# Zero products in the prologue and among the first scores, a later spread of the maxima's lead, and a reordered first fetch

## The chip, the cores and the metric

The kernel runs on one core of a Trainium2 chip. The metric is the time of one execution on the device in microseconds (us); a time quoted for a version is the median over several executions.

## What is computed

A layer of cross-attention, then a mixture-of-experts feed-forward layer, each with a residual and with a layer norm (no learned scale) ahead of it. Eight batches of 512 queries and 512 context rows, width 256, 16 heads of 16; 8 experts with hidden width 512, two chosen for each token.

```python
q = split_heads(layernorm(x) @ wq.T + bq); k = split_heads(ctx @ wk.T + bk); v = split_heads(ctx @ wv.T + bv)
x = x + softmax(q @ k.T * 16 ** -0.5) @ v  (heads joined) @ wo.T + bo
z = layernorm(x)
p = softmax((z @ Wg + bg) / 5.0); the two largest of the 8, divided by their sum, are the gates
x = x + sum over the two experts of gate * (gelu(z @ W1[e] + b1[e]) @ W2[e] + b2[e])
```

## The kernel before, in words

All engines are programmed by hand, each with its own list of instructions in order; semaphores tie them together. Attention comes first (about 530 us), then 71 tiles of 128 tokens go through the experts.

**Attention.** The 16 heads of a batch are four groups of four (`NG`), so there are 32 groups u = 0 to 31 over the eight batches. A group has eight steps p (`NP`): four key tiles or query tiles by two pairs of heads. Each score matrix is made twice. `score` (line 1489) makes query-by-key scores, of which VectorE (DVE) takes the negative row maximum (`reduce_max`, line 1070). When the eight maxima of a group are there, TensorE (PE) turns them with a transposition called MT (line 1529), ScalarE (ACT) copies the result to `mT`, and SyncE (SP) writes it as one more row into the stacked queries `q_st` (`put_max`, line 476). Then `score_t` (line 1502) makes key-by-query scores with the maximum already subtracted; ACT takes the exponential (line 1004), and `pv` (line 1515) multiplies it with the values. Queries and keys are split into high and low parts, stored to DRAM (`store_parts`, line 467) and fetched back in a stacked layout (`load_stack`, line 450); row 48 of each half of `k_st` is all ones (line 661).

**The ring.** `score` and `score_t` share three PSUM buffers (`RINGS`), taken in the fixed order of `ring_order` (line 173). An operation may start when the one three places ahead in that order has been read: by DVE's maximum for a score, by ACT's exponential for a transposed score (`slot`, line 1479). In a step PE does, in order, the transposed score, the scores that `ahead(u, p)` names (line 166), a `pv` in the steps 2, 4, 6 and, for the group before, 0, and then the pieces that `units` gives (line 132): MT of the next group, and the transpositions and projections of the batches around it (CT, XT, K, Q, V; tables in lines 35 to 48).

**The lead.** `EARLY` (line 152) names 12 scores made before the main loop: all eight of group 0 and four of group 1. From then on the scores of group u + 2 are made beside the transposed scores of group u. The 12 scores in between (rest of group 1, all of group 2) are made in group 0: two in each of the steps 0 to 3, one in each of the steps 4 to 7. MT(u + 1) stands in step 0 of group u, and in step 2 where u is 0.

**Prologue.** PE begins with six products of zeros (`WARM`, line 1613, on `xgT`, set to zero at line 1377), then does ten pieces for batch 0 and for the values (`PROLOGUE`, line 150), the last of them V1, then `EARLY`. DVE sets all of `k_st` to zero (line 1379), takes the layer norm's sums of batch 0 (`ln`), applies it (`apply_first`, line 1099; it waits for a power taken by GpSimd, POOL), splits the first keys (`split_first`, line 1246), does the sums of batch 1, and splits the queries. SP's list is in lines 650 to 677: inputs, a wait for the zeroed tiles (`ones_set`, line 658), the rows of ones, `load_x(1)`, the keys' store, the queries' store, the loads of stack 0 (keys, then queries), of stack 1, and so on.

**SP's body** (line 579) is a fixed list for each batch; an entry that waits holds all behind it. For batch 0 it runs: `put_max(0, 1)`, the keys' and the queries' stores for batch 1, `put_max(0, 2)`, `load_stack(1, 0)`, `put_o(0)`, two more stores, `put_max(0, 3)`, `load_stack(1, 1)`, `put_o(1)`, `put_recip(0, 0)`. `put_o` (line 483) stores a group's output and sends its denominators to `den`. DVE inverts them (`reciprocals`, line 1105) in step 4 of group 2 (line 1357), behind that step's maximum and ahead of the next one's, when the denominators of groups 0 and 1 have both landed.

```python
def slot(n):                                  # line 1479
    if n >= RINGS:
        kind, u, p = ORDER[n - RINGS]
        pe.wait_ge(exp_done if kind == "ST" else max_free, NP * u + p + 1)
...
if (g, p) == (2, 4):                          # line 1357, DVE
    reciprocals(i, 0)
```

## Time and profile before

| | us |
|---|---|
| median of 3 executions | 814.66 (814.49 to 865.75) |
| the profiled execution | 813.99 |
| its span, first to last instruction | 812.3 |
| PE busy in it | 760.8 (94%) |
| DVE busy | 611.5 (75%) |
| ACT busy | 462.9 (57%) |
| POOL busy | 393.7 (48%) |

All times below are counted from the start of the span. A fp32 product runs as two passes, so an instruction of the program appears as two matrix instructions there. A wait is written in brackets behind an instruction: how long its engine stood idle just before it, and what ended that.

### The profile page before, as it was taken

What the parts mean: (1) busy time and instruction counts of PE and PEld (TensorE: products, weight loads), DVE (VectorE), ACT (ScalarE), POOL (GpSimd) and SP (SyncE); (2) the same over time, 40 slices, a digit from 0 to 9 for tenths busy, and PEclk for the clock granted to TensorE, in tenths of its full rate; (3) what the DMA queues carried; (4) which work ended last, traced back from release to release, by engine and by line L of the source; (5) the groups of instructions that cost most, each with busy time, mean ns of one, the idle gap of its engine ahead of it and who ended that gap; (6) DMA issues with size and microseconds to landing.
All of it is one profiled execution on the core that took longest, in us unless ns stands there. A gap on an engine that the chain in (4) does not pass through costs nothing.

```text
span 812.3 us, 16357 instructions
## 1 busy us (share of the span) xinstructions
PE 760.8 (94%) x4698; PEld 456.6 (56%) x4698; DVE 611.5 (75%) x1123; ACT 462.9 (57%) x679; POOL 393.7 (48%) x354
## 2 busy tenths in 40 slices
PE   8599999999999999999999988769999989999995
PEld 4243434444444444444444433239989879999994
DVE  6786678788788789779778788637786887777774
ACT  3057767766767766766776765744345434444441
POOL 6406134638628728718725613343344455444444
PEclk9679999999999999999999999969999999999998
DMA  6866666657757767747657568775445456444441
GB/s 215 211 157 203 175 188 211 203 188 230 227 180 236 227 177 249 201 153 265 192 160 274 165 167 300 246 263 99 72 93 80 78 127 117 69 79 76 74 69 12
DMA packets 93740, 136.24 MB, mean 168 GB/s; under 512 B 15464, under 2 KB 53320, under 8 KB 93272
## 3 DMA queue, kind: packets, MB, share of 16 engines
q1 hardware_dynamic: 79144, 116.80, 48.2%
q0 software_dynamic: 13296, 17.09, 11.9%
q10 hardware_dynamic: 1216, 1.31, 0.5%
q8 instruction: 43, 0.70, 0.4%
q14 instruction: 41, 0.34, 0.2%
HBM read 71.25 MB, written 64.04 MB: 167 GB/s over the span
## 4 chain that ended last, share of the span: by engine, by line
PE 79%; DVE 7%; ACT 5%; issue 3%; DMA 3%; POOL 2%; SPq 0%; DVEq 0%; POOLq 0%; ACTq 0%
PE ps_pv L1524 13%; PE ring L1648 12%; PE ring L1666 12%; PE ring L1511 10%; PE ps_x L1552 7%; PE ring L1498 7%; PE ps_x L1570 4%; DVE negm L1076 4%; PE ring L1657 4%; PE ps_x L1562 3%; ACT probs L1004 3%; PE ps_x L1542 3%; PE ps_x L1579 2%; PE ps_pv L1639 2%; POOL xs_dram L781 1%
## 5 line engine op out<-in xcount | busy, mean ns | idle before, releaser
L1076 DVE TENSOR_REDUCE negm<-ring 128x2 f32<-128x1024 f32 x256 | 310.1, 1221 | 76.9 <-PE ring L1498 74.9
L1004 ACT ACTIVATE probs<-ring 128x1024 f32<-128x1024 f32 x256 | 260.6, 1024 | 83.7 <-PE ring L1511 82.9
L890 POOL DMA_INDIRECT out<-y_sb,xs x71 | 110.3, 1553 | 141.9 <-DMA out<-y_sb,xs 84.5
L1524 PE MATMUL ps_pv<-probs,v_aug 128*32 128x512 f32 x1024 | 139.8, 618 | 6.9 <-ACT probs L1004 6.9
L1511 PE MATMUL ring<-q_st,k_st 64*128 64x512 f32 x512 | 128.0, 499 | 6.2 <-DVE negm L1076 6.2
L1498 PE MATMUL ring<-k_st,q_st 64*128 64x512 f32 x512 | 110.2, 431 | 12.2 <-ACT probs L1004 5.2
L1511 PEld LDWEIGHTS ring<-q_st,k_st 64*128 64x128 f32 x512 | 48.4, 187 | 104.8 <-issue 72.5
L1038 ACT CAST xsT_hi<-ps_pv 128x256 fp32r<-128x256 f32 x71 | 26.4, 372 | 133.3 <-PE ps_pv L1639 133.3
L781 POOL DMA_INDIRECT xs_dram<-xg,rows x64 | 64.3, 1005 | 50.8 <-DVEq L1244 31.9
L1666 PE MATMUL ring<-w_hi,hT_hi 128*128 x284 | 85.3, 300 | 0.1
L1666 PE MATMUL ring<-w_lo,hT_hi 128*128 x284 | 80.1, 282 | 0.0
L1666 PE MATMUL ring<-w_hi,hT_lo 128*128 x284 | 79.6, 280 | 0.0
L1412 DVE TENSOR_TENSOR h_pre<-ring,b_sb 128x512 f32<-128x512 f32 x71 | 48.9, 689 | 26.9 <-PE ring L1648 24.3
L1498 PEld LDWEIGHTS ring<-k_st,q_st 64*128 64x128 f32 x512 | 50.7, 195 | 27.6 <-DVE negm L1076 8.8
L1648 PE MATMUL ring<-w_hi,xsT_hi 128*128 x142 | 59.3, 418 | 7.0 <-DVE xsT_lo L1400 6.8
L821 POOL CAST qk_hi<-qk 128x512 fp32r<-128x512 f32 x28 | 17.1, 610 | 91.0 <-ACT qk L942 60.4
L837 POOL TENSOR_TENSOR v_aug<-v_flat,bv_sb 128x256 f32<-128x256 f32 x32 | 22.8, 729 | 78.5 <-PE ps_pv L1524 68.6
L1648 PE MATMUL ring<-w_hi,xsT_lo 128*128 x142 | 56.9, 401 | 0.0
L1648 PE MATMUL ring<-w_lo,xsT_hi 128*128 x142 | 56.7, 399 | 0.0
L1666 PEld LDWEIGHTS ring<-w_hi,hT_hi 128*128 128x128 f32 x284 | 53.6, 189 | 0.2 <-issue 0.2
L1666 PEld LDWEIGHTS ring<-w_lo,hT_hi 128*128 128x128 f32 x284 | 53.6, 189 | 0.0
L1666 PEld LDWEIGHTS ring<-w_hi,hT_lo 128*128 128x128 f32 x284 | 53.5, 188 | 0.0
(195 smaller groups left out, 1226.0 us busy)
## 6 DMA issues: line engine op xcount, KB each, us to landing
k_st<-k_dram SPq DMA_DIRECT2D x64, 192.0 KB
q_st<-q_dram SPq DMA_DIRECT2D x64, 192.0 KB
xs<-xs_dram SPq DMA_DIRECT2D x71, 132.5 KB, 2.4
k_dram<-qk_hi SPq DMA_DIRECT2D x32, 256.0 KB
q_dram<-qk_hi SPq DMA_DIRECT2D x32, 256.0 KB
o_dram<-oT SPq DMA_DIRECT2D x32, 256.0 KB, 4.0
w_dram<-w_sb SPq DMA_DIRECT2D x12, 512.0 KB, 3.9
w_hi<-w_dram SPq DMA_DIRECT2D x11, 512.0 KB, 7.7
```

Source lines behind the costliest of these rows:

```text
L781: pool.indirect_dma_start(out=xs_dram, out_offset=bass.IndirectOffsetOnAxis(ap=rows[:, k, t:t + 1], axis=0), in_=xg[:, t, :], in_offset=No ...
L890: pool.indirect_dma_start(out=out, out_offset=bass.IndirectOffsetOnAxis(ap=xs[j % AHEAD][:, TOKEN:TOKEN + 1].bitcast(I32), axis=0), in_=y_ ...
L1004: nc.scalar.activation(probs[:, kt, 2 * jp:2 * jp + 2, :], ring[PLACE["ST", u, p] % RINGS][:], ACT.Exp).then_inc(exp_done, 1)
L1076: nc.vector.tensor_reduce(negm[:, v % 2, :, jp, kt], ring[PLACE["MX", v, p] % RINGS][:], AX.X, ALU.max, negate=True).then_inc(max_free, 1)
L1412: v.tensor_tensor(h_pre[:, j % 2, :], ps_h[j % 2], b1_sb[:, bass.ds(e, 1), :].rearrange("p o h -> p (o h)"), ALU.add).then_inc(f_h_out, 1)
L1498: mm = nc.tensor.matmul(ps[:, h, :], q_st[lo:lo + HALF, 2 * g + jp, kt * P:(kt + 1) * P], k_st[lo:lo + HALF, 2 * g + jp, :], start=True, s ...
L1511: mm = nc.tensor.matmul(ps[:, h, :], k_st[lo:lo + HALF, 2 * g + jp, kt * P:(kt + 1) * P], q_st[lo:lo + HALF, 2 * g + jp, :], start=True, s ...
L1524: mm = nc.tensor.matmul(ps_pv[2 * DH * j:2 * DH * (j + 1), :], v_aug[:, kt, HPG * g + j, :], probs[:, kt, j, :], start=(kt == 0), stop=(kt ...
L1552: mm = nc.tensor.matmul(ps[:, half], w[:, c, f * P:(f + 1) * P], act_t[:, c, half], start=(c == 0), stop=(c == DC - 1))
L1570: mm = nc.tensor.matmul(ps[:, (t % 2) * D:(t % 2 + 1) * D], numT[:, c, t * P:(t + 1) * P], wo_sb[:, c, :], start=(c == 0), stop=(c == DC - 1))
L1648: mm = nc.tensor.matmul(ps_h[j % 2], x[:, j % 2, c, :], w[:, bass.ds(e, 1), c, :].rearrange("p o h -> p (o h)"), start=(n == 0), stop=(n = ...
L1666: mm = nc.tensor.matmul(ps_y[j % 2][:, 0:D], h[:, j % 2, c, :], w[:, bass.ds(e, 1), c, :].rearrange("p o d -> p (o d)"), start=(n == 0), s ...
```

## The change

- `ahead` and `units`: the scores between `EARLY` and the steady lead of two groups are spread over three groups. Group 0 makes one score in each step (eight instead of twelve); groups 1 and 2 make two in the steps 0 and 2 and one in the others (ten instead of eight). From group 3 on all is as before. MT(1) moves from step 2 to step 5 of group 0, MT(2) from step 0 to step 4 of group 1, MT(3) from step 0 to step 2 of group 2.
- PE, behind the prologue: three products of zeros, 128 by 512, once the projection K1a has been read. Then, behind each early score from the fourth on, a product of zeros of 384 columns (`IDLE`) into `ps_pv`, and two of 512 columns ahead of MT(0).
- DVE, prologue: `k_st` is set to zero in two pieces, the quarter of the first group behind the sums of batch 0, the rest behind `apply_first`, and so ahead of the first keys' split.
- SP, prologue: `load_x(1)` ahead of the wait for the zeroed tiles, which now counts one more; the load of the first keys' stack ahead of the first queries' store.
- SP, batch 0: `load_stack(1, 0)` ahead of `put_max(0, 2)`. In the other batches nothing moves.

```diff
--- before.py
+++ after.py
@@ -132,7 +132,7 @@
 def units(i, g, p):
 
     u, out = NG * i + g, []
-    if p == (2 if u == 0 else 0) and u + 1 < G:
+    if p == {0: 5, 1: 4, 2: 2}.get(u, 0) and u + 1 < G:
         out.append(("MT", u + 1))
     last = i == B - 1
     if last and (g, p) in LAST_COUNT:
@@ -151,6 +151,7 @@
 
 EARLY = [(0, p) for p in range(NP)] + [(1, p) for p in range(NP // 2)]
 WARM = 6
+IDLE = 3 * P
 
 
 def times(name, b):
@@ -165,9 +166,12 @@
 
 def ahead(u, p):
 
-    if u == 0:
-        rest = [(1, q) for q in range(NP // 2, NP)] + [(2, q) for q in range(NP)]
-        return rest[2 * p:2 * p + 2] if p < NP // 2 else rest[p + NP // 2:p + NP // 2 + 1]
+    if u < 3:
+
+        first = NP * (u + 1) + NP // 2 + (0, 0, 2)[u]
+        n = first + p + (0 if u == 0 else (p > 0) + (p > 2))
+        many = 2 if u > 0 and p in (0, 2) else 1
+        return [divmod(k, NP) for k in range(n, n + many)]
     return [(u + 2, p)] if u + 2 < G else []
 
 
@@ -447,12 +451,12 @@
                     sp.wait_ge(full["CT1"], b)
                 sp.dma_start(kv[:], kv_tiles[:, b * NT:(b + 1) * NT, :]).then_inc(kv_in, 16)
 
-            def load_stack(b, g):
+            def load_stack(b, g, kinds="KQ"):
                 if b > 0:
 
                     sp.wait_ge(st_full, NP * (NG * (b - 1) + g + 1))
                     sp.wait_ge(max_full, NP * (NG * (b - 1) + g + 1))
-                for dst, src, stored in ((k_st, k_dram, k_stored), (q_st, q_dram, q_stored)):
+                for dst, src, stored in [{"K": (k_st, k_dram, k_stored), "Q": (q_st, q_dram, q_stored)}[kind] for kind in kinds]:
                     sp.wait_ge(stored, 16 * PARTS * (2 * b + g // 2 + 1))
                     settle(sp, passed_sp)
                     for h in range(2):
@@ -600,10 +604,12 @@
                 if not more:
                     for e in (0, 1, 2):
                         load_w1_hi(e)
+                if i == 0:
+                    load_stack(i + 1, 0)
                 put_max(i, 2)
-                if more:
+                if 0 < i < B - 1:
                     load_stack(i + 1, 0)
-                else:
+                if not more:
                     for e in (3, 4):
                         load_w1_hi(e)
                 put_o(NG * i)
@@ -655,14 +661,15 @@
             sp.dma_start(wg_sb[:], wg.rearrange("(c p) e -> p c e", p=P)).then_inc(weights_in, 16)
             for dst, src in ((bg_sb, bg), (bv_sb, bv), (bo_sb, bo)):
                 sp.dma_start(dst[:], src.partition_broadcast(P)).then_inc(weights_in, 16)
-            sp.wait_ge(ones_set, 4)
+            load_x(1)
+            sp.wait_ge(ones_set, 5)
             for h in range(2):
                 row = HALF * h + ROW_M
                 sp.dma_start(k_st[row:row + 1, :, :].bitcast(F32), oT[0:1, 0, :].unsqueeze(1).to_broadcast([1, H // 2, S])).then_inc(ones_in, 16)
-            load_x(1)
             store_parts("K", 0, 0)
+            load_stack(0, 0, "K")
             store_parts("Q", 0, 0)
-            load_stack(0, 0)
+            load_stack(0, 0, "Q")
             load_stack(0, 1)
             load_kv(1)
             store_parts("Q", 0, 1)
@@ -1376,10 +1383,11 @@
 
             nc.vector.memset(xgT[:, 0, :], 0.0).then_inc(warm_set, 1)
             nc.vector.memset(step[:], 0.0)
-            nc.vector.memset(k_st[:].bitcast(F32), 0.0).then_inc(ones_set, 1)
             for part in ("stats0", "stats1", "sums"):
                 ln(part, 0)
+            nc.vector.memset(k_st[:, 0:2, :].bitcast(F32), 0.0).then_inc(ones_set, 1)
             apply_first()
+            nc.vector.memset(k_st[:, 2:, :].bitcast(F32), 0.0).then_inc(ones_set, 1)
             split_first("K", 0)
             for part in ("stats0", "stats1", "sums"):
                 ln(part, 1)
@@ -1618,9 +1626,18 @@
                 if name == "V0":
                     pe.wait_ge(weights_in, 16 * 6)
                 misc(name, 0)
-            for v, p in EARLY:
+
+            pe.wait_ge(done["K1a"], 1)
+            for n in range(3):
+                nc.tensor.matmul(ring[2][:, 1, :], xgT[:, 0, 0:P], xgT[:, 0, :], start=True, stop=True)
+            pe.wait_ge(done["V1"], 1)
+            for n, (v, p) in enumerate(EARLY):
                 score(v, p)
+                if n >= RINGS:
+                    nc.tensor.matmul(ps_pv[:, 0:IDLE], xgT[:, 0, 0:P], xgT[:, 0, 0:IDLE], start=True, stop=True)
                 if (v, p) == (0, NP - 1):
+                    for k in range(2):
+                        nc.tensor.matmul(ps_pv[:], xgT[:, 0, 0:P], xgT[:, 0, :], start=True, stop=True)
                     misc("MT", 0)
             pe.wait_ge(ones_in, 32)
             for i in range(B):
```

## Rows read from the trace of the kernel before

**Rows 1.** The page: granted clock in 40 slices; the chain's shares by engine.

```profile
PEclk9679999999999999999999999969999999999998
...
PE 79%; DVE 7%; ACT 5%; issue 3%; DMA 3%; POOL 2%; SPq 0%; DVEq 0%; POOLq 0%; ACTq 0%
```

**Rows 2.** Windows: stretch, length, PE, PEld, DVE, ACT, POOL busy; PEclk, DMA, GB/s.

```profile
24.50:25.00 0.50, 0.00 (x0) 0.00 (x0) 0.00 (x0) 0.00 (x0) 0.50 (x1) 0.92 1.07 168
...
48.50:49.00 0.50, 0.50 (x8) 0.00 (x0) 0.50 (x2) 0.00 (x0) 0.00 (x0) 0.68 0.04 13
```

**Rows 3.** Timeline, PE's opening products: start, us, what; PEld is weight loads.

```profile
1.52 6.85 PE L1613 MATMUL ring<-xgT 128*128 128x512 f32 x12 [1.52 <-DVE xgT L1377]
...
6.92 0.19 PEld L1613 LDWEIGHTS ring<-xgT 128*128 128x128 f32 x1 [0.24 <-issue]
...
7.35 0.19 PEld L1613 LDWEIGHTS ring<-xgT 128*128 128x128 f32 x1 [0.24 <-issue]
```

**Rows 4.** Timeline of PE, last prologue piece to group 1.

```profile
20.86 1.89 PE L1562 MATMUL ps_pv<-wv_sb,kvT 128*128 128x256 f32 x8
26.13 1.65 PE L1498 MATMUL ring<-k_st,q_st 64*128 64x512 f32 x6 [3.38 <-DMA q_st<-q_dram]
...
39.90 0.79 PE L1511 MATMUL ring<-q_st,k_st 64*128 64x512 f32 x2 [0.43 <-DVE negm L1076]
...
49.83 0.66 PE L1542 MATMUL ps_x<-ident,kv 128*128 128x128 f32 x4 [0.34 <-ACT mT L948]
50.42 0.51 PE L1511 MATMUL ring<-q_st,k_st 64*128 64x512 f32 x2
...
60.55 0.50 PE L1511 MATMUL ring<-q_st,k_st 64*128 64x512 f32 x2
```

**Rows 5.** Timeline of DVE: first eight maxima, and the first reciprocals.

```profile
26.97 9.14 DVE L1076 TENSOR_REDUCE negm<-ring 128x2 f32<-128x1024 f32 x8 [3.14 <-PE ring L1498]
...
85.91 0.35 DVE L1108 RECIPROCAL den<-den 128x32 f32<-128x32 f32 x1 [0.39 <-DMA den<-oT]
```

**Rows 6.** Chain of work in group 0 at full clock: start, us, what.

```profile
53.12 1.00 PE ps_pv L1524 x8
...
54.70 0.43 PE ring L1511 x2
55.13 0.23 PE ring L1498 x2
55.38 1.13 PE ps_x L1552 x4
```

**Rows 7.** Timeline of DVE in the prologue.

```profile
2.28 3.47 DVE L1379 MEMSET k_st<- 128x4096 f32 x1 [0.80 <-issue]
...
8.98 2.85 DVE L1102 TENSOR_SCALAR xn<-x_all,mv,rstd 128x256 f32<-128x256 f32 x4 [1.24 <-POOL rstd L736]
...
12.84 0.43 DVE L1252 CAST qk_hi<-qk 128x512 fp32r<-128x512 f32 x1 [1.01 <-ACT qk L942]
```

**Rows 8.** View of the tile x_all, first 12 us: its two loads.

```profile
DMA to landing us min/median/max: 4.7/5.8/6.9
```

**Rows 9.** Timeline of SP in the prologue: start and duration of DMA issues.

```profile
5.79 1.56 SPq L661 DMA_DIRECT2D k_st<-oT  x2
...
14.09 0.33 SPq L473 DMA_DIRECT2D k_dram<-qk_hi  x1
...
17.87 0.80 SPq L473 DMA_DIRECT2D q_dram<-qk_hi  x2
...
21.37 0.78 SPq L459 DMA_DIRECT2D q_st<-q_dram  x2
```

**Rows 10.** Windows: the microsecond behind the keys' store.

```profile
17.00:18.00 1.00, 1.00 (x4) 0.52 (x3) 0.74 (x2) 0.13 (x1) 0.89 (x2) 1.00 0.00 0
```

**Rows 11.** Timeline of SP in group 2.

```profile
78.66 0.55 SPq L480 DMA_DIRECT2D q_st<-mT  x1
...
82.23 0.60 SPq L492 DMA_DIRECT2D den<-oT  x1
```

## Prediction, made before the changed kernel ran

> **What bounds the kernel now.** I began with the page's slices and its chain. The chain is 79% PE, and the granted clock is 0.9 or more in all but three of the 40 slices of 20.3 us: the second, the third, and one near the end of attention [rows 1]. The change touches only the first two of these. Narrow windows give the edges. The clock fell from 1.0 (2.4 GHz) to 0.5 (1.2 GHz) inside the stretch 24.5 to 25.0: its mean of 0.92 puts the fall at about 24.9. In 48.5 to 49.0 the mean of 0.68 puts the return at about 48.8 [rows 2]. The timeline of PE tells what it did: the last piece of the prologue ends at 20.86 + 1.89 = 22.75, then PE waits for the queries' fetch until 26.13 [rows 4]. So the clock fell some 2.2 us into a wait for a DMA, and stayed low for 23.9 us, through all early scores and the first three steps of group 0. It came back once PE had work without waits.
>
> Three stretches follow. From 0 to 26.13 the chain runs over DVE's split, SP's stores and the fetches. From 26.13 to the first transposed score at 39.90 (13.77 us) DVE sets the pace: eight maxima take 9.14, so 1.14 each [rows 5]. Group 0 takes 60.55 - 39.90 = 20.65, of which the steps 0 to 2, mostly at half clock, are 50.42 - 39.90 = 10.5, and the steps 3 to 7, at full clock, 10.1 [rows 4]. From there PE bounds the work for most of the span, so what the first 60 us gain or lose is carried to the end.
>
> **The start of the early scores, 1.1 us later.** The inputs land 4.7 us after an issue at the earliest [rows 8], so x of batch 0, issued at 0.8 us (an estimate from the start of the list), is there at about 5.5. DVE's zeroing of `k_st` ended at 2.28 + 3.47 = 5.75 [rows 7]. Taking it out of the way therefore starts the sums 0.1 to 0.25 earlier, not 3.5. The zeroing costs 3.47/4096 elements. Its first quarter (0.87) fits into the 1.24 that DVE waits for POOL [rows 7]: nothing. The other three quarters, 2.6 us, stand behind `apply_first`, which ended at 8.98 + 2.85 = 11.83 and will end near 11.7: done at 14.3. The first keys' split started at 12.84 [rows 7] and let SP's store go at 14.09 [rows 9], so it now ends near 14.3 + 1.25 = 15.55. SP's rows of ones, 1.56 of issue that were over at 7.35 [rows 9], now start only at 14.35 and end at 15.9. The keys' store goes at 15.95 instead of 14.09, 1.9 late.
>
> The store's data were through at 17.0, since nothing moved in 17.0 to 18.0 [rows 10]: 2.9 after its first issue. So the keys' fetch is issued at about 18.95 and takes SP some 0.9, and the queries' store goes at 19.95 instead of 17.87. The queries' split has by then been done for about 1 us. From store to fetch it was 21.37 - 17.87 = 3.5 [rows 9], so the queries' fetch goes at 23.45. It took 26.13 - 21.37 = 4.76 to the first score [rows 4, 9], with an equal amount of keys ahead of it in the queue. Between the whole 4.76 and half of it lies my 3.7: now the keys are out of the way. The first score comes at 27.2, 1.1 later than before, with bounds at 25.9 and 28.2. `load_x(1)` issued earlier is hidden: the sums of batch 1 now wait for DVE.
>
> **The early scores, 0.55 us longer.** The three products behind the prologue run beside that wait. The opening products are zeros too, and their last passes come 0.43 apart [rows 3], so 512 columns in two passes cost 0.86. Three run from 22.8 to 25.5. The wait left is 1.7 us; before, the clock fell 2.2 into its wait. I take it to stay at 1.0, by a small margin.
>
> At full clock a pair of scores in a stream costs 0.23 [rows 6] and a zero product of 384 columns 2 x 0.32. A projection block of four passes of 256 columns, 0.86 by that rate, took 1.13 behind a score [rows 6], so I add 0.2 for the change of operands: 1.1 a loop, against DVE's 1.14 a maximum. So up to MT(0) DVE stays the bound: 0.45 to the first maximum (it was 0.84 [rows 4, 5]), then 9.14. The two wide products before MT(0) fall into a wait for the last two maxima (2 x 1.14 against 1.7) and cost nothing. Behind MT(0) (0.3) the four scores of group 1 are PE's: 4 x 1.1 before the first transposed score, which DVE alone would have let go 1.1 earlier. Sum: 0.45 + 9.14 + 0.3 + 4.4 = 14.3, against 13.77. If PE were not held, 13.0.
>
> **Group 0, 5.65 us shorter.** The steps 3 to 7 are kept at 10.1, plus 0.2 for MT(1). The steps 0 to 2 now hold three pairs of both kinds (3 x 0.66), one `pv` of 1.0 [rows 6] and two transpositions (2 x 0.6 [rows 4]): 4.2, plus some 0.5 for a score that waits for an exponential. 15.0 instead of 20.65. Here the smaller lead counts: with two scores in each step DVE would need at least 2 x 1.14 for a step and be the bound.
>
> **Groups 1 and 2, 2.0 us longer.** Two more scores each are 2 x 2 x 0.23 = 0.9. In group 2, which has no projections in its first steps, the fourth score in a row waits for a maximum: 0.3, an estimate from 1.2 of DVE against the 1.0 `pv` beside it. The rest is SP's queue. MT(3) moves two steps back, at 10.1/5 = 2.0 a step [rows 4] nearly 4 us, and `put_max(0, 3)`, issued at 78.66 [rows 11], waits for it, by about 3.4 after what it already stood behind. Behind it stand `load_stack(1, 1)` and `put_o(1)`, whose denominators were issued at 82.23 [rows 11]. DVE already waited 0.39 for them at 85.91 [rows 5]: no slack. So DVE will stand still for about 3.2 in step 4. With three buffers and a projection of 1.9 in step 5 PE feels only the end of that: I take 0.8, between 0 and 3.2. `put_max(0, 2)`, now behind `load_stack(1, 0)`, goes about 4 us later; it too may land late, but beside a wait for the last exponential of group 1: nothing. The first denominators, 3.6 us from issue to landing here, bound that at 0.6. From group 3 on nothing has moved.
>
> **The sum.** +1.1 + 0.55 - 5.65 + 2.0 = -2.0 us. The profiled execution took 813.99 (span 812.3 and 1.7 around it), so it becomes 812.0; the median shown is 0.67 above that execution. I forecast 812.4, 2.0 under 814.4, which lies between the two. The ends: with the start 0.2 early, the early scores at 13.0, group 0 at 14.5 without a wait and only the 0.9 of the extra scores, -0.2 - 0.8 - 6.15 + 0.9 = -6.3, which gives 808.1. With the start 2.0 late, the early scores at 14.5, group 0 at 16 and the 3.2 wholly on the path, 2.0 + 0.7 - 4.65 + 4.4 = +2.5, which gives 816.9.
>
> **Rivals.** (a) The late parts are hidden after all: the early scores start no later and DVE's wait is covered. For it: PE has three buffers, and the keys leave the queue. Against: the zeroing stands in front of the split. -2.0 - 1.1 - 0.8 gives 810.5; with the ends above, down to 808.
>
> (b) DVE's wait for the denominators is all on the path: 3.2 - 0.8 = 2.4 more, 814.8. For it: no slack in [rows 5]; against: three buffers.
>
> (c) The zero products can't load their weights beside the scores. In the opening products loads of 0.19 ran within passes 0.43 apart [rows 3], which speaks against it, but there both were of one shape. Four loads of 0.19 in the open make a loop 0.87 + 0.76 = 1.6. The five loops before MT(0) are mostly covered by the buffers; the four behind it cost 4 x 0.5, and some 0.4 stays of the others: 814.8. The Trainium skill ("TensorE: Matmul & The Clock Gate", The mechanism, in its part on packing small matmuls) says that a weight load overlaps running products only when their row groups differ; a product on all 128 rows shares some with each score. By that rule this case would hold, and the opening products disagree.
>
> (d) Slower than before: the clock falls in the wait behind the three products, and the zero products then hold PE at the low level. It decides when the fetch lands so late that this wait is as long as the one in which the clock fell before, after about 27.7. At 1.2 GHz a loop is 2.2 against 1.14: five loops put MT(0) 5.3 late, the four behind it cost 4.4 more, together 9.7 over my sum: 822. Against: PE then works without a gap, and that is when the clock came back at 48.8; if it does within two or three loops, the buffers hide nearly all of it and the forecast stands.
>
> (e) The change doesn't hold the clock: it falls in the first steps of group 0, where PE waits for DVE and for exponentials. Seven us of group 0 at half clock would cost 3.5: 815.9.
>
> **How the numbers follow.** Forecast 0.52 (own range 810.5 to 814.7), (a) 0.16, (b) 0.10, (c) 0.06, (d) 0.05, (e) 0.08, something else 0.03. 808 to 817 takes in all but (d), the unknown, and the outer part of each. A measurement of this kernel tells about 2%, 16 us, from no change. Faster by that would need nearly three times group 0's gain: 0.02. Slower by it needs (d) over a longer stretch than worked out: 0.02. Within it: 0.96.
>
> **What would show it.** Clock 1.0 from 20 to 60 us; the first early score at 27.2, the first transposed score near 41.5; group 0 at 15 us; DVE waiting about 3 us for denominators in group 2, and PE less than 1 us of that. It is wrong if the early scores start before 26, if loops take over 1.3, or if groups 1 and 2 lose more than 4 us.

## The result, and the profile of the changed kernel

The changed kernel takes 825.98 us (median), the kernel before, timed beside it, 816.57. The ratio, over those executions of each that are not in a slower state, is 1.0105, with a 95% interval of 1.0078 to 1.0132: about 1% slower. The forecast was 812.4 with a range of 808 to 817, so the time lies above the range and on the other side of "before". It is still within 2%. The profiled execution took 821.28 (span 819.6, 7.3 more than before), and the stages below are read from it. The page, its line of granted clock and its chain by engine:

```profile
PEclk9799999999999999999999999969999999999998
...
PE 71%; DVE 8%; DMA 7%; ACT 5%; issue 5%; POOL 2%; SPq 1%; DVEq 0%; POOLq 0%; ACTq 0%
```

Against [rows 1] the third slice has gained the full clock and the second has not. PE has lost 8 points of the chain; DMA has gained 4, and issue 2. Windows (stretch, length, busy time of PE, PEld, DVE, ACT, POOL; PEclk, DMA share, GB/s) give the edges of the low clock:

```profile
30.00:32.00 2.00, 0.95 (x6) 0.56 (x6) 2.00 (x2) 0.00 (x0) 2.00 (x2) 0.88 0.96 254
32.00:34.00 2.00, 1.12 (x3) 0.68 (x4) 2.00 (x3) 0.00 (x0) 1.90 (x1) 0.50 0.99 247
...
40.00:42.00 2.00, 2.00 (x6) 0.61 (x6) 1.23 (x1) 0.00 (x0) 0.00 (x0) 0.56 0.00 0
```

A mean of 0.88 over 2 us puts the fall from 1.0 (2.4 GHz) to 0.5 (1.2 GHz) at about 31.5, one of 0.56 the return at about 41.75: 10.2 us at half clock, where [rows 2] have 23.9. The timeline of PE over the same time:

```profile
24.18 2.74 PE L1632 MATMUL ring<-xgT 128*128 128x512 f32 x6
30.08 0.95 PE L1506 MATMUL ring<-k_st,q_st 64*128 64x512 f32 x6 [3.16 <-issue]
32.88 0.79 PE L1506 MATMUL ring<-k_st,q_st 64*128 64x512 f32 x2 [1.85 <-DVE negm L1083]
33.61 1.65 PE L1637 MATMUL ps_pv<-xgT 128*128 128x384 f32 x2
35.18 0.79 PE L1506 MATMUL ring<-k_st,q_st 64*128 64x512 f32 x2
...
41.96 0.49 PE L1506 MATMUL ring<-k_st,q_st 64*128 64x512 f32 x2
...
50.12 0.50 PE L1519 MATMUL ring<-q_st,k_st 64*128 64x512 f32 x2
...
60.91 1.13 PE L1560 MATMUL ps_x<-kvT,wk_sb 128*128 128x256 f32 x4 [0.77 <-ACT mT L955]
...
66.09 0.50 PE L1519 MATMUL ring<-q_st,k_st 64*128 64x512 f32 x2
```

The three zero products end at 26.92, and the first score goes at 30.08, not 27.2. It waits for the queries' fetch, issued at 26.07; the row names no releaser, but in [rows 4] the same wait ended with that fetch. Three scores still run at full clock, PE stands 1.85 for DVE's first maximum, and in that wait the clock falls. From 32.88 PE shows no gap: a score and its zero product repeat every 2.30 (35.18 - 32.88) at half clock. DVE's maximum is no longer the pace. DVE's timeline shows the late zeroing, and a last split of queries ahead of the first maximum that takes 2.74 where its like took 0.69:

```profile
12.42 2.62 DVE L1390 MEMSET k_st<- 128x3072 f32 x1 [0.59 <-issue]
...
15.36 0.69 DVE L1261 TENSOR_TENSOR qk_lo<-qk,qk_hi 128x512 fp32r<-128x512 f32 x1
...
28.96 2.74 DVE L1261 TENSOR_TENSOR qk_lo<-qk,qk_hi 128x512 fp32r<-128x512 f32 x1
31.62 4.60 DVE L1083 TENSOR_REDUCE negm<-ring 128x2 f32<-128x1024 f32 x4
```

Against [rows 4, 5], the stages from the same starts (us):

| | before | after | difference | forecast |
|---|---|---|---|---|
| first early score | 26.13 | 30.08 | +3.95 | +1.1 |
| early scores, to the first transposed score | 13.77 | 20.04 | +6.27 | +0.55 |
| group 0 | 20.65 | 15.97 | -4.68 | -5.65 |
| groups 1 and 2 | 30.12 | 32.06 | +1.94 | +2.0 |
| start of group 3 | 90.67 | 98.15 | +7.48 | -2.0 |
| span | 812.3 | 819.6 | +7.3 | -2.0 |

All of the loss stands at the start of group 3. It is in the first two stages. Group 0 fell short of its term by 1.0, and groups 1 and 2 came out at theirs.

### The profile page after: what moved, and what is told of

Read it like the earlier page. It is cut to its first block, busy times and chain, and to the rows that moved or that the text cites. A ratio compares the mean times of both kernels' runs of the same rounds, so it can differ in the third digit from the quotient of the medians.

```text
span 819.6 us, 16415 instructions
## 1 busy us (share of the span) xinstructions
PE 769.8 (94%) x4726; PEld 460.2 (56%) x4726; DVE 615.7 (75%) x1124; ACT 463.1 (57%) x679; POOL 394.3 (48%) x354
## 4 chain that ended last, share of the span: by engine, by line
PE 71%; DVE 8%; DMA 7%; ACT 5%; issue 5%; POOL 2%; SPq 1%; DVEq 0%; POOLq 0%; ACTq 0%
PE ps_pv L1532 13%; PE ring L1519 10%; PE ring L1665 9%; PE ring L1683 9%; PE ring L1506 7%; PE ps_x L1560 7%; DMA out<-y_sb,xs 4%; PE ps_x L1578 4%; ACT probs L1011 3%; PE ps_x L1570 3%; PE ring L1674 3%; PE ps_x L1550 2%; DVE negm L1083 2%; PE ps_x L1587 2%; PE ps_pv L1656 1%
## 5 line engine op out<-in xcount | busy, mean ns | idle before, releaser
L1532 PE MATMUL ps_pv<-probs,v_aug 128*32 128x512 f32 x1024 | 137.5, 609 | 5.7 <-ACT probs L1011 5.7
L1506 PE MATMUL ring<-k_st,q_st 64*128 64x512 f32 x512 | 107.2, 417 | 11.1 <-ACT probs L1011 5.5
```

What stands on the lines that cost most here:

```text
L1506: mm = nc.tensor.matmul(ps[:, h, :], q_st[lo:lo + HALF, 2 * g + jp, kt * P:(kt + 1) * P], k_st[lo:lo + HALF, 2 * g + jp, :], start=True, s ...
L1532: mm = nc.tensor.matmul(ps_pv[2 * DH * j:2 * DH * (j + 1), :], v_aug[:, kt, HPG * g + j, :], probs[:, kt, j, :], start=(kt == 0), stop=(kt ...
```

## The experiments

Each one's diff is against the changed kernel unless it says otherwise. None leaves out a part of the computation; the zero products are work beside it. The table is read from the starts in PE's timelines, each of one profiled execution: how long the six opening products of zeros took, the end of V1, the first early score S, the time from it to the first transposed score, and groups 0 to 2. The ratio is to the kernel before, timed beside each, and is taken as in the result, so it can differ a little from that of the medians.

| | opening | V1 ends | S | early scores | g0 | g1 | g2 | ratio [95%] |
|---|---|---|---|---|---|---|---|---|
| before | 6.85 | 22.75 | 26.13 | 13.77 | 20.65 | 14.55 | 15.57 | |
| after | 8.44 | 24.35 | 30.08 | 20.04 | 15.97 | 15.28 | 16.78 | 1.0105 [1.0078, 1.0132] |
| e1 no early zeros | 7.29 | 23.19 | 29.93 | 16.86 | 18.56 | 15.28 | 17.16 | 1.0085 [1.0058, 1.0112] |
| e2 old prologue | 8.17 | 24.07 | 26.69 | 15.10 | 15.97 | 15.29 | 17.53 | 0.9998 [0.9975, 1.0021] |
| e3 seven products | 8.28 | 24.19 | 30.14 | 17.44 | 15.96 | 15.29 | 17.08 | 1.0105 [1.0067, 1.0142] |
| e4 old lead | 6.81 | 22.71 | 30.37 | 20.92 | 19.23 | 14.55 | 15.58 | 1.0089 [1.0060, 1.0119] |
| e5 e2, later reciprocals | 8.19 | 24.10 | 27.08 | 15.11 | 15.96 | 15.30 | 16.52 | 0.9969 [0.9948, 0.9990] |
| e6 old memset | 6.82 | 22.73 | 27.03 | 21.05 | 15.96 | 15.30 | 17.50 | 1.0059 [1.0028, 1.0089] |
| e7 old fetch | 7.18 | 23.09 | 27.02 | 18.15 | 15.97 | 15.29 | 17.98 | 1.0039 [1.0009, 1.0069] |
| e8 POOL waits | 7.36 | 23.27 | 30.24 | 21.84 | 15.96 | 15.28 | 17.89 | 1.0090 [1.0055, 1.0125] |
| e9 e5, zeros to MT(0) only | 7.31 | 23.22 | 26.57 | 17.67 | 18.19 | 15.30 | 16.50 | 1.0022 [1.0003, 1.0042] |
| e10 e5, no zeros | 7.59 | 23.50 | 26.68 | 13.77 | 18.62 | 15.28 | 16.51 | 1.0014 [0.9993, 1.0034] |
| e11 before, with the zeros | 7.83 | 23.74 | 27.07 | 15.11 | 18.21 | 14.55 | 15.57 | 0.9977 [0.9953, 1.0001] |
| e12 e9, four products | 8.33 | 24.23 | 27.59 | 13.08 | 19.19 | 15.30 | 16.49 | 1.0010 [0.9990, 1.0030] |

In every row V1 ends 15.9 later than the opening products are long, so its scatter over 1.6 us is theirs, whatever the edit. With the old prologue S moves with it: 26.13 to 27.59 in seven rows, with a mean of 26.83. With the new one it does not: 29.93 to 30.37 in five rows, with a mean of 30.15. "Before" has one of the shortest openings, so of the +3.95 some 3.3 is what the new prologue usually costs.

### The prologue

**e2**: the prologue of before on DVE and SP, the zero products and the spread lead kept.

```diff
-            load_x(1)
-            sp.wait_ge(ones_set, 5)
+            sp.wait_ge(ones_set, 4)
...
+            load_x(1)
             store_parts("K", 0, 0)
-            load_stack(0, 0, "K")
             store_parts("Q", 0, 0)
-            load_stack(0, 0, "Q")
+            load_stack(0, 0)
...
+            nc.vector.memset(k_st[:].bitcast(F32), 0.0).then_inc(ones_set, 1)
             for part in ("stats0", "stats1", "sums"):
                 ln(part, 0)
-            nc.vector.memset(k_st[:, 0:2, :].bitcast(F32), 0.0).then_inc(ones_set, 1)
             apply_first()
-            nc.vector.memset(k_st[:, 2:, :].bitcast(F32), 0.0).then_inc(ones_set, 1)
```

> The changed kernel with the prologue of before on DVE and SP (k_st zeroed in one piece ahead of the sums, load_x(1) behind the rows of ones, keys and queries of stack 0 fetched behind both stores); zero products and spread lead stay. Theory A with a late fetch as its trigger: first early score back at 26 to 27, three products cover the wait, clock stays at 1.0, first early to first transposed score 14 to 15 us, group 0 15 to 16, groups 1 and 2 2 us longer than before; total 2 to 4 us below the kernel before, so some 11 to 13 below the changed one. Theory B': the products hold PE whatever the fetch does: first score at 26, stretch still 18 to 20, total 3 to 5 us below the changed kernel and still above the one before. Theory C: total at least 5 us above the kernel before.

Measured: 817.49, ratio 0.9998. Its timeline of PE:

```profile
23.91 2.74 PE L1630 MATMUL ring<-xgT 128*128 128x512 f32 x6
26.69 0.97 PE L1504 MATMUL ring<-k_st,q_st 64*128 64x512 f32 x6
28.50 0.50 PE L1504 MATMUL ring<-k_st,q_st 64*128 64x512 f32 x2 [0.85 <-DVE negm L1082]
28.93 0.91 PE L1635 MATMUL ps_pv<-xgT 128*128 128x384 f32 x2
29.78 0.50 PE L1504 MATMUL ring<-k_st,q_st 64*128 64x512 f32 x2
```

The products fill the wait, the clock is 1.00 in all windows from 24 to 58, and a loop takes 1.27 to 1.28 (29.78 - 28.50). So the loss of the change is its prologue: 825.98 - 817.49 = 8.5 us between the medians, and 0.0107 between the ratios. The gain over before that the old prologue should have laid open is not there yet.

**e6** puts the zeroing back into one piece ahead of the sums; **e7** puts the keys' fetch back behind the queries' store. Each undoes one of the two prologue edits.

```diff
# e6
-            sp.wait_ge(ones_set, 5)
+            sp.wait_ge(ones_set, 4)
...
+            nc.vector.memset(k_st[:].bitcast(F32), 0.0).then_inc(ones_set, 1)
             for part in ("stats0", "stats1", "sums"):
                 ln(part, 0)
-            nc.vector.memset(k_st[:, 0:2, :].bitcast(F32), 0.0).then_inc(ones_set, 1)
             apply_first()
-            nc.vector.memset(k_st[:, 2:, :].bitcast(F32), 0.0).then_inc(ones_set, 1)
# e7
             store_parts("K", 0, 0)
-            load_stack(0, 0, "K")
             store_parts("Q", 0, 0)
-            load_stack(0, 0, "Q")
+            load_stack(0, 0)
```

> The changed kernel with k_st zeroed in one piece ahead of the sums again; the earlier load_x(1), the keys' fetch ahead of the queries' store, zero products and lead stay. Theory M (the moved zeroing holds the first keys' split, and with it the rows of ones on SP): the keys' store goes at 14 to 15.5 instead of 16.8, first early score at 27.5 to 28.5 instead of 30.1. Theory F (the keys' fetch ahead of the queries' store is the larger part): first score at 29 or later. The rest by the clock: if it falls in the wait, 17 to 20 us to the first transposed score, else 15. Total 2 to 8 us below the changed kernel.

> The changed kernel with the first keys fetched behind the queries' store again; the zeroing in two pieces, zero products and lead stay. Theory M: keys' store still at 16.8, first early score at 28.5 to 29.5 instead of 30.1. Theory F: first score at 28 or earlier. Total 0 to 5 us below the changed kernel.

Measured: 820.87 and 820.3, with S at 27.03 and 27.02. SP's list in the changed kernel, then in e6 and in e7:

```profile
15.07 1.55 SPq L668 DMA_DIRECT2D k_st<-oT  x2
16.76 0.35 SPq L477 DMA_DIRECT2D k_dram<-qk_hi  x1
...
20.40 0.80 SPq L463 DMA_DIRECT2D k_st<-k_dram  x2
21.31 0.83 SPq L477 DMA_DIRECT2D q_dram<-qk_hi  x2
...
26.07 0.79 SPq L463 DMA_DIRECT2D q_st<-q_dram  x2
```

```profile
14.07 0.34 SPq L477 DMA_DIRECT2D k_dram<-qk_hi  x1
...
17.42 0.80 SPq L463 DMA_DIRECT2D k_st<-k_dram  x2
18.33 0.83 SPq L477 DMA_DIRECT2D q_dram<-qk_hi  x2
...
23.07 0.79 SPq L463 DMA_DIRECT2D q_st<-q_dram  x2
```

```profile
16.82 0.35 SPq L477 DMA_DIRECT2D k_dram<-qk_hi  x1
...
19.33 0.80 SPq L477 DMA_DIRECT2D q_dram<-qk_hi  x2
...
22.84 0.78 SPq L463 DMA_DIRECT2D q_st<-q_dram  x2
```

Against [rows 9], the late zeroing alone (e7) puts the keys' store 2.7 back but the queries' only 1.46, and 3.51 pass from that to their fetch, as before. The early fetch alone (e6) puts the queries' store 0.46 back, and then 4.74 pass to their fetch. With both, the wait for the keys to be stored (20.40 - 16.76 = 3.64) begins 2.7 later and has the queries' store behind it: 3.4 late, and 4.76 more to the fetch. Each edit alone costs 0.9 of S against the profile of before, the two together 3.95. The 0.9 lies within the scatter of the old prologue's rows; the 3 us from one edit to both does not.

Both still lose more than this 0.9, by the clock: PE's timeline in e7, where the three products ended at 25.66:

```profile
27.02 0.96 PE L1505 MATMUL ring<-k_st,q_st 64*128 64x512 f32 x6 [1.36 <-issue]
28.84 0.68 PE L1505 MATMUL ring<-k_st,q_st 64*128 64x512 f32 x2 [0.87 <-DVE negm L1082]
...
31.03 0.79 PE L1505 MATMUL ring<-k_st,q_st 64*128 64x512 f32 x2
```

Waits of 1.36 and 0.87 were enough: the clock falls at 29.0, the next loop takes 2.19 (28.84 to 31.03), and the clock is back at 35.8. In e6, with 1.73 and 0.86, the clock was low from 28.3 to 41.9.

### The wait behind the products, and DVE

**e1** keeps the three products behind the prologue and leaves out those among the early scores; **e3** makes seven of the three.

```diff
# e1
                 score(v, p)
-                if n >= RINGS:
-                    nc.tensor.matmul(ps_pv[:, 0:IDLE], xgT[:, 0, 0:P], xgT[:, 0, 0:IDLE], start=True, stop=True)
                 if (v, p) == (0, NP - 1):
-                    for k in range(2):
-                        nc.tensor.matmul(ps_pv[:], xgT[:, 0, 0:P], xgT[:, 0, :], start=True, stop=True)
# e3
-            for n in range(3):
+            for n in range(7):
```

> The changed kernel without the zero products among the early scores (both the 384-column ones and the two wide ones); the three behind the prologue, the new prologue and the spread lead stay. Theory A (the early zero products at half clock hold PE; in the profile the stretch from the first early score to the first transposed score is 20.0 us against 13.8 before): this stretch falls back to 13.5 to 14.5, the first score stays near 30, the clock stays low through group 0, which takes 17 to 21 us; the total falls by 1 to 5 us below the changed kernel, but stays 2 us or more above the one before. Theory B (the late fetch is the loss and the products only fill a wait): the stretch stays over 17, total unchanged within 1 us. Theory C (the spread lead is the loss): total unchanged within 1 us, group 0 still 16.

> The changed kernel with seven zero products behind the prologue instead of three, so that they end near the landing of the fetch. Theory A: the clock no longer falls, first score unchanged near 29 to 30, stretch to the first transposed score 14 to 15 instead of 20, group 0 15 to 16; total 5 to 6 us below the changed kernel, about 2 to 4 above the one before (late fetch 3 to 4, groups 1 and 2 2, less group 0's 5 us, plus noise). Theory B' (the loops are too long even at full clock): the clock stays at 1.0 and the stretch stays over 17. Theory C: total unchanged within 2 us.

Measured: 824.9 and 823.7. In e3 PE has no gap ahead of the first score, but it stands 1.64 for the first maximum. The clock held until 34.6 and was back at 38.0: early scores 17.44 for 20.04. But S stays at 30.14, and the scores are still 2.3 longer than at full clock in e2. Group 3 starts 2.2 earlier than in the changed kernel, which the ratio, with its interval of 1.0067 to 1.0142, does not show. In e1 the early scores took 16.86, more than the 13.77 of before, with no zero product in them. The reason stands on DVE and POOL, whose timelines in e1 are:

```profile
26.15 6.00 DVE L1259 CAST qk_hi<-qk 128x512 fp32r<-128x512 f32 x1 [6.76 <-DMA q_dram<-qk_lo]
32.19 0.69 DVE L1261 TENSOR_TENSOR qk_lo<-qk,qk_hi 128x512 fp32r<-128x512 f32 x1
...
33.86 9.14 DVE L1083 TENSOR_REDUCE negm<-ring 128x2 f32<-128x1024 f32 x8
```

```profile
27.22 4.65 POOL L819 TENSOR_TENSOR x_all<-x_all,bo_sb 128x1024 f32<-128x1024 f32 x2
```

A cast that takes 0.43 in [rows 7] takes 6.00 and ends 0.28 behind POOL's two additions (27.22 + 4.65 = 31.87). The last splits wait for the queries' stores to be through. With the late stores they fall beside POOL's additions, and the first maximum stands behind them, 3.9 after S. The Trainium skill ("SBUF — State Buffer", SBUF: two separate sides) says that some DVE operations share a pair of ports with GpSimd as an exclusive lock, so that the one that comes second stands for the other's whole instruction. The 6.00 against 0.43 agrees, except that the cast stood through both additions and not through one alone.

**e8** makes POOL's first two additions wait for the last split.

```diff
+                    pool.wait_ge(split_done, 8)
```

> The changed kernel with POOL's two additions of the bias to x (batches 0 and 1) waiting until DVE's four first splits are done. Theory P (in the changed kernel DVE's last splits fall beside POOL's work and are held by it: 2.7 us for a subtraction that took 0.7 before, and the first maximum comes 1.5 us behind the first score instead of 0.8): the last split ends 1.5 to 2 us earlier, the first maximum comes 0.5 to 0.9 behind the first score; total 0.5 to 1.5 us lower, more where the clock is low. Rival (PE and not DVE holds the stretch, as the loops at half clock are 2.3 us): the first maximum comes earlier but the stretch to the first transposed score stays within 0.5 us, total unchanged.

Measured: 824.94, not below the changed kernel. The splits then end at 29.1, and the first maximum, at 31.07, comes 0.83 after S, as soon as its score is there; in the changed kernel it was 1.54. But the clock fell at 29.4, still ahead of S, and came back at 46.4: early scores 21.84. From the sixth maximum on, DVE stands 0.98 to 1.07 for PE ahead of each. So DVE's 0.7 is not what holds these scores; PE at half clock with zero products is.

### The lead

**e4** has the old lead (with SP's order for batch 0 that goes with it) and the rest of the change. **e5** is e2 with DVE's first reciprocals two steps later. **e11** is the kernel before with the zero products alone, the last hunk of the change.

```diff
# e4
-    if p == {0: 5, 1: 4, 2: 2}.get(u, 0) and u + 1 < G:
+    if p == (2 if u == 0 else 0) and u + 1 < G:
...
+    if u == 0:
+        rest = [(1, q) for q in range(NP // 2, NP)] + [(2, q) for q in range(NP)]
+        return rest[2 * p:2 * p + 2] if p < NP // 2 else rest[p + NP // 2:p + NP // 2 + 1]
# e5, against e2
-                        if (g, p) == (2, 4):
+                        if (g, p) == (2, 6 if i == 0 else 4):
```

> The changed kernel with the lead of before (scores of groups 1 and 2 made within group 0, MT and SP order of batch 0 as before); zero products and new prologue stay. Theory A: the early stretch stays near 20; group 0 at full clock with DVE as the bound takes 17 to 18 instead of 16, groups 1 and 2 fall back to 30.1 together from 32.1; total unchanged within 2 us of the changed kernel. Theory C (the spread lead and the queue behind the later MT are the loss): total 5 us or more below the changed kernel.

> The version with the prologue of before, zero products and spread lead, and DVE's first reciprocals (batch 0, groups 0 and 1) moved from step 4 to step 6 of group 2. Theory D (group 2 is longer because DVE stands still for the denominators that the later MT(3) holds back on SP's queue; 3.4 us in that version): the wait falls under 0.7, group 2 falls from 17.5 to 16.0 to 16.5 us, groups 0 and 1 stay at 16.0 and 15.3; total 1 to 1.5 us lower. Rival (the ring: extra scores wait for maxima): the wait goes but group 2 stays over 17 us.

> The kernel before with the zero products alone (three behind the prologue, loops, two wide): old prologue, old lead. Theory A: clock held at 1.0 in most runs, first early to first transposed score 15.1, group 0 17.5 to 19.5 with DVE as its bound (12 maxima), groups 1 and 2 30.1; total 0 to 2 us below before. Rival (zero products alone do nothing or cost): total 1 us or more above before.

Measured: 824.78, 814.71 and 815.61. The lead is not where the loss is (e4: group 0 is 3.3 longer, groups 1 and 2 are 1.9 shorter, and the total is as high; 1.0 of its group 0 against e11's stands under a second fall of the clock, from 55.6 to 59.0). DVE's wait for the denominators, in the changed kernel, and the same instruction in e5:

```profile
95.41 0.35 DVE L1115 RECIPROCAL den<-den 128x32 f32<-128x32 f32 x1 [2.69 <-DMA den<-oT]
```

```profile
88.98 0.34 DVE L1114 RECIPROCAL den<-den 128x32 f32<-128x32 f32 x1
```

In e2 it was 3.42 long. Two steps later it is gone, and group 2 falls from 17.53 to 16.52: the wait cost 1.0 of its 3.42. In PE's timeline the wait behind it is 0.20 in the changed kernel and 0.94 in e2:

```profile
96.90 0.50 PE L1519 MATMUL ring<-q_st,k_st 64*128 64x512 f32 x2 [0.20 <-DVE negm L1083]
```

```profile
89.33 0.50 PE L1517 MATMUL ring<-q_st,k_st 64*128 64x512 f32 x2 [0.94 <-DVE negm L1082]
```

In both, DVE's wait is 2.5 longer than PE's (2.69 - 0.20 and 3.42 - 0.94), and so it is in e7 (3.89 and 1.40): PE feels only what goes beyond 2.5. e5 is the one version whose interval lies below before, 0.9969. With the clock held on both sides, e5's groups 0 to 2 take 47.78 and e11's 48.33: the spread lead with the later reciprocals is worth 0.55, since 2.25 of group 0 comes back as 1.70 in groups 1 and 2. Without the later reciprocals (e2) the three groups take 48.79, and the spread lead costs 0.46. The intervals of e5 and e11 overlap, so the totals do not tell the two apart.

### The zero products

**e10** is e5 without any, **e9** e5 with those up to MT(0) only, **e12** e9 with four behind the prologue in place of three.

```diff
# e10, against e5
-            for n in range(3):
-                nc.tensor.matmul(ring[2][:, 1, :], xgT[:, 0, 0:P], xgT[:, 0, :], start=True, stop=True)
...
-                if n >= RINGS:
-                    nc.tensor.matmul(ps_pv[:, 0:IDLE], xgT[:, 0, 0:P], xgT[:, 0, 0:IDLE], start=True, stop=True)
...
-                    for k in range(2):
-                        nc.tensor.matmul(ps_pv[:], xgT[:, 0, 0:P], xgT[:, 0, :], start=True, stop=True)
# e9, against e5
-                if n >= RINGS:
+                if RINGS <= n < NP:
# e12, against e9
-            for n in range(3):
+            for n in range(4):
```

> The same version without any zero product behind the prologue: spread lead and later reciprocals alone on the kernel before. Theory A (the gain is the clock's; the lead only shifts work between groups): clock 0.5 from 25 to 45 or later, first early to first transposed score 13.8, group 0 18 to 19, groups 1 and 2 15.3 and 16.5; total within 1.5 us of the kernel before. Rival (the lead is the gain, the products only cost): total as low as or lower than with the products, 2 us or more below before.

> The version with the prologue of before, zero products, spread lead and the later reciprocals, without the zero products behind the four early scores of group 1. Theory A (at full clock these four loops of 1.27 us are PE's and hold the first transposed score by 1.2 us over DVE's pace): first early to first transposed score 13.8 to 14.1 instead of 15.1; but group 0 then starts with DVE behind and gets back all but 0.5 us; total 0 to 1 us lower. Rival (PE without these products lets the clock fall in group 0): group 0 takes 17 us or more in the profile, total 1 to 3 us higher.

> The version without the loops of group 1, with four zero products behind the prologue instead of three. They end 0.86 us later, at 26.4 to 27.9 by the run's opening, against a fetch that lands at 26.1 to 27.1. Theory A (in some runs the clock still falls in the rest of the wait, and that is what spreads the times): a narrower spread than with three and a median 0 to 1.5 us lower. Rival (the wait left is too short to matter, the fourth product only delays the first score in late runs): median 0.3 to 0.9 us higher.

Measured: 817.56, 818.35 and 817.99, 2.9 to 3.6 above e5 (0.0041 to 0.0053 by the ratios). Without the products the clock is at 0.5 from 26.4 to 46.9, and the early scores take 13.77, as in the kernel before, which was at half clock too. Group 0 then pays 2.7 for the steps at half clock. e12 is the clean case of the other: PE stands at no time ahead of S, the clock holds, the early scores take 13.08, and with no products behind MT(0) PE waits for DVE there; the clock falls at 41.5 and group 0 takes 19.19. The products behind MT(0) hold the first transposed score back by 15.11 - 13.08 = 2.0, and with them group 0 is 19.19 - 15.96 = 3.2 shorter.

e9's early scores tell little of its edit, as the clock fell at 29.3, ahead of where it differs from e5. PE's timelines of e9 and of e11 up to there:

```profile
26.57 0.95 PE L1504 MATMUL ring<-k_st,q_st 64*128 64x512 f32 x6 [0.77 <-issue]
28.38 0.50 PE L1504 MATMUL ring<-k_st,q_st 64*128 64x512 f32 x2 [0.86 <-DVE negm L1082]
28.81 1.24 PE L1635 MATMUL ps_pv<-xgT 128*128 128x384 f32 x2
```

```profile
27.07 0.96 PE L1499 MATMUL ring<-k_st,q_st 64*128 64x512 f32 x6 [0.76 <-issue]
28.89 0.50 PE L1499 MATMUL ring<-k_st,q_st 64*128 64x512 f32 x2 [0.85 <-DVE negm L1077]
29.32 0.91 PE L1630 MATMUL ps_pv<-xgT 128*128 128x384 f32 x2
```

The waits are the same to 0.01; in e9 the clock fell, in e11 it held. Three products leave the clock to chance even in front of the old prologue.

## Why the prediction was wrong, by its own steps

**The start, +1.1, was +3.95.** Its terms were short one after the other. The second piece of the zeroing began at 12.42, not at 11.7, so the rows of ones went at 15.07 and the keys' store at 16.76 (forecast 15.95). The wait for the keys to be stored was 3.64, not 3.0, so the queries' store went at 21.31 (19.95). From it to the fetch I took 3.5, as before; with a keys' fetch ahead of it the same step takes 4.76 (4.74 in e6, but 3.51 in e7, where no fetch is in front). The last term, 3.7 from fetch to score, was 4.0. What the step did not see is that the two edits do more than add: the second makes SP wait for what the first delays. So the start passed even the bound of 28.2.

**The clock "stays at 1.0, by a small margin": it fell, and this is the larger miss.** It made the early scores +6.27 in place of +0.55. Either miss alone turns the sign, by estimates from the two tables: with the measured start and e2's early scores of 15.10, +3.95 + 1.33 - 4.68 + 1.94 = +2.5; with the forecast's start and the measured scores, +1.1 + 6.27 - 4.68 + 1.94 = +4.6. The step had a wait of 1.7 behind the products. It was 3.16. Even the forecast's own start would not have been safe: e6, with a wait of 1.73, lost the clock too. The wait that counts is not this one alone, as a second follows three scores later, for DVE's first maximum (1.85 here, 1.64 in e3, 0.85 to 0.87 in e2, e5 to e7, e9, e11 and e12). I counted the time from the first score to the first maximum (0.84 in [rows 4, 5]) as time, not as a risk to the clock. Nor did I see that the late stores put the last splits beside POOL's work and so make this wait longer.

**Rival (d), at 0.05, is what happened, and my reason against it is what failed.** It said that PE then works without a gap and that the clock comes back within two or three loops. It came back at the end of the fourth loop here, and in e6 and e8 only in the wide products behind the fifth. The return at 48.8 that I argued from came in a stretch of the kernel's own products, not in one mixed with zero products. At half clock a loop was 2.30 (2.2 in the rival). From MT(0) on the clock was back, so the last four loops took 1.27 and not 2.2. That the rival's 822 is near the profiled 821.28 is in part luck: the start was 2.9 later than it had, and the median was 825.98.

**The early scores at full clock, 14.3, were 15.1** (e2, e5, e11). Up to MT(0) DVE was the bound, as forecast: its eight maxima took 9.14 without a gap in all three, and MT(0) came 9.8 behind S (forecast 9.6). PE came to MT(0) no earlier, though: in e2 five loops and the two wide products fill 28.50 to 36.51, and the eighth maximum ended at 36.36. Behind MT(0) the term that was mis-sized is the loop: it took 1.27, not 1.1, so it was 5.3 and not 4.7 to the first transposed score. The loop lies between this and the 1.6 of rival (c). In e2's rows a score takes 0.43 to the next start (28.50 to 28.93), where a stream has 0.23, and the zero product behind it 0.85 (28.93 to 29.78), where its columns make 0.64. So each change of operands costs 0.2, about one load of 0.19. The loads of that zero product:

```profile
28.93 0.30 PEld L1635 LDWEIGHTS ps_pv<-xgT 128*128 128x128 f32 x2 [0.24 <-issue]
```

The Trainium skill's rule for loads ("TensorE: Matmul & The Clock Gate", The mechanism) says that a load overlaps running products only when their row groups differ. The trace agrees at the changes of operands, but not for the second load of the zero product. Both its loads were over by 29.23, 0.55 ahead of its end, which is more than its second pass of 0.32. So the second load ran beside the first pass, on the same rows.

**Group 0, 15.0, was 15.97**, the same to 0.01 in seven kernels. One named cause is MT(1), which I gave 0.2: PE stands 0.77 for ACT's copy behind it (60.91). The forecast did not part the clock from the lead here. The clock is worth 2.4 with the old lead (e11: 20.65 to 18.21) and 2.7 with the new one (e10 to e5). The rest of the 4.68 is the smaller lead, most of which groups 1 and 2 give back.

**Groups 1 and 2, +2.0, were +1.94.** SP sent `put_max(0, 3)` and the denominators 9.9 and 10.5 later than in [rows 11], 6.3 of it the later start of group 2, and DVE stood 2.69 (forecast 3.2). But that the sum came out is luck: PE felt 0.20 of this wait, where I took 0.8, and the extra scores cost 1.70 without it (e5), where I took 0.9 + 0.3. Rival (b), the wait wholly on the path, is out by PE's 0.20. Rival (a), the late parts hidden, is out by the start. Rival (e), the clock falling in group 0, is not what the change does, but e12 shows that it happens without the products behind MT(0), and e4 that it can happen with them under the old lead. The two issues, in SP's timeline of the changed kernel:

```profile
88.52 0.55 SPq L484 DMA_DIRECT2D q_st<-mT  x1
...
92.72 0.60 SPq L496 DMA_DIRECT2D den<-oT  x1
```

Put together: with the old prologue and the reciprocals later (e5) the clock holds. The early scores and groups 0 to 2 then differ from before by +1.34 - 4.69 + 1.70 = -1.65, against the forecast's 0.55 - 5.65 + 2.0 = -3.1. So about half of the gain is there, and that e5's total (0.9969, some 2.5 us) is near the -2.0 of my sum is more than its stages show. The sum went wrong mainly over what the prologue's two edits cost, directly and through the clock. The rest of the execution, behind group 2, takes from 723 to 730 us in these profiles, without relation to the edits. In the rest of attention it goes with the clock: 438.7 us at a mean granted clock of 0.99 in the changed kernel, 445.9 at 0.97 in e6. Behind attention the cause is open, so single totals are not read closely here.

## What to carry to other kernels

A wait moved ahead of other issues on a queue costs what stands behind it, and two edits that are cheap alone can add when the second waits for what the first delays: try each alone. Filler work that is to hold the clock must reach over every wait with room to spare, the second one too. Where it falls short it can cost more than none, since it then holds the engine at half clock: early scores and group 0 together took 35.86 in e9 and 32.39 in e10, though their totals do not differ clearly. Price what the clock is worth in a stage before paying for it: without filler behind MT(0) the early scores took 13.08 at full clock (e12) and 13.77 at half (e10), because another engine set the pace.

## What the runs showed of the hardware that I had not expected

- PE without a gap did not get the clock back soon. From the end of PE's last wait to the return it was 7.0 us in e7, 8.9 in the changed kernel, 13.1 in e6 and 14.1 in e8, all with the same mix of scores and zero products (5.3 in e3, the shortest). With the kernel's own products alone it was 4.2 to 4.5 in the kernel before, e1 and e10, and 5.5 in e12. No run here parts the zeros from the rest of the mix.
- The clock fell after waits of 0.77 and 0.86 with 1 us of scores between them (e9), and in another execution held through the same two (e11). In e3 it fell 1.9 behind the end of PE's one wait of 1.64, while PE worked without a gap.
- The six opening products, alike in all versions, took from 6.81 to 8.44, and the end of the prologue's work on PE followed them to within 0.01. The scatter lies in one step: the passes come 0.85 apart at first and 0.43 later, as at half and at full clock. The step came between 4.2 and 4.8 in the kernel before, and at about 7.6 in the changed kernel, whose opening is the longest. Its products, and the loads of their weights about that step:

```profile
1.52 8.44 PE L1621 MATMUL ring<-xgT 128*128 128x512 f32 x12 [1.52 <-DVE xgT L1384]
```

```profile
6.80 0.34 PEld L1621 LDWEIGHTS ring<-xgT 128*128 128x128 f32 x1 [0.52 <-issue]
7.65 0.19 PEld L1621 LDWEIGHTS ring<-xgT 128*128 128x128 f32 x1 [0.51 <-issue]
8.08 0.19 PEld L1621 LDWEIGHTS ring<-xgT 128*128 128x128 f32 x1 [0.24 <-issue]
```

- DVE's cast of 0.43 took 6.00 beside POOL's additions (e1), and a subtraction of 0.69 took 2.74 in the changed kernel.
